# Key turns of the second attention split around the experts, and weight splits moved

## What was changed

Four of the eight key turns now stand before the experts, in pairs behind shared up blocks, and four after the experts, in pairs behind the shared up blocks of the second half; `shared_up` takes one of its two products at a time, and the first product of the second block goes ahead of the counts of the second half. The first two weight splits move into the expert loop and behind it, the next four to later slots of the attention, and SyncE's order follows.

```diff
@@ -369,13 +369,13 @@
             for e in (2, 3, 4, 7):
                 weights1(e)
             max_rows(0)
+            max_rows(1)
             sp.wait_ge(w_lo, 3)
             weights1(5)
-            max_rows(1)
             max_rows(2)
+            max_rows(3)
             sp.wait_ge(w_lo, 6)
             weights1(6)
-            max_rows(3)
 
             sp.wait_ge(disp1_in, 16 * 2 * NT)
             sp.wait_ge(tab_ok, 1)
@@ -661,9 +661,9 @@
                 k_high(t)
             ex0(1)
             sh_tanh(0, 1)
+            k_evac(0)
             sh_tanh(0, 2)
-            for t in range(0, NT, 2):
-                k_evac(t)
+            k_evac(2)
 
             def xd_evac(e):
                 act.wait_ge(xdT_ps, e + 1)
@@ -695,11 +695,13 @@
                 if e + 1 < E:
                     h_tanh(e + 1)
                 oe_evac(e)
+                if e in (E - 3, E - 2):
+                    split_high(e - (E - 3))
 
             for m in range(HC):
                 sh_tanh(1, m)
                 if m < 2:
-                    split_high(m)
+                    k_evac(4 + 2 * m)
 
             def misc_evac(key, dst, src):
                 n = USE[key]
@@ -767,8 +769,7 @@
             q_split(6)
             q_split(7)
             q_evac(6)
-            split_high(2)
-            split_after = {3: 3, 6: 4, 9: 5}
+            split_after = {5: 2, 9: 3, 12: 4, 15: 5}
             for i in range(NSLOT):
                 u, c = divmod(i, 3)
                 exp_t(u, c)
@@ -1026,9 +1027,9 @@
             slots0(1)
             k_low(range(2, NT))
             swiglu_shared(0, 1)
+            k_evac(1)
             swiglu_shared(0, 2)
-            for t in range(1, NT, 2):
-                k_evac(t)
+            k_evac(3)
             v.memset(bias3[:, :], 0.0).then_inc(zeros_ok, 1)
             residual(0, 2, 4, sho_ps, 1, xs_ok)
 
@@ -1048,10 +1049,13 @@
             for e in range(E):
                 if e + 1 < E:
                     swiglu_expert(e + 1)
+                if e == E - 1:
+                    split_low(0)
+                    split_low(1)
             for m in range(HC):
                 swiglu_shared(1, m)
                 if m < 2:
-                    split_low(m)
+                    k_evac(5 + 2 * m)
             dve.wait_ge(sh_ok, HC * NP2)
             dve.wait_ge(zero_out, 16 * 2)
             dve.wait_ge(zero1_out, 16 * E)
@@ -1156,7 +1160,7 @@
             for n in range(6, LEAD):
                 nat_max(n)
             q_evac(7)
-            split_after = {1: 2, 4: 3, 7: 4, 10: 5}
+            split_after = {7: 2, 10: 3, 13: 4, 16: 5}
             for i in range(NSLOT):
                 u, c = divmod(i, 3)
                 if i + LEAD < NSLOT:
@@ -1321,7 +1325,7 @@
                                   k == 0, k == KC - 1)
                 last.then_inc(lg0_ps, 1)
 
-            def shared_up(p, m):
+            def shared_up(p, m, c):
                 n = HC * p + m
                 pe.wait_ge(x1T_ok, KC * (p + 1))
                 pe.wait_ge(sw_in, 16 * 5)
@@ -1333,11 +1337,12 @@
                 elif p > 0:
                     pe.wait_ge(h0_ok, E)
                     pe.wait_ge(sh_ok, n - 1)
-                for c, w in enumerate((sw1_sb, sw3_sb)):
-                    for k in range(KC):
-                        last = mm(ps[:, up_bank(p, m) + c, :], w[:, k, m * P:(m + 1) * P], xT[:, k, 512 * p:512 * p + 512],
-                                  k == 0, k == KC - 1)
-                last.then_inc(sh_ps, 1)
+                w = (sw1_sb, sw3_sb)[c]
+                for k in range(KC):
+                    last = mm(ps[:, up_bank(p, m) + c, :], w[:, k, m * P:(m + 1) * P], xT[:, k, 512 * p:512 * p + 512],
+                              k == 0, k == KC - 1)
+                if c == 1:
+                    last.then_inc(sh_ps, 1)
 
             def count(i, o):
 
@@ -1371,6 +1376,8 @@
                     pe.wait_ge(lg0_ok, NP2)
                 elif t == 1:
                     pe.wait_ge(cum0_ok, NP2)
+                elif t == NT // 2:
+                    pe.wait_ge(oe0_ok, E)
                 elif t % 2 == 0:
                     pe.wait_ge(ktb_act, t // 2)
                 else:
@@ -1385,20 +1392,22 @@
             sums_back(3)
             x1_turn(0)
             logits0(0)
-            shared_up(0, 0)
+            shared_up(0, 0, 0)
+            shared_up(0, 0, 1)
+            x1_turn(1)
             cum0(0)
-            x1_turn(1)
             logits0(1)
+            shared_up(0, 1, 0)
             cum0(1)
-            shared_up(0, 1)
-            shared_up(0, 2)
+            shared_up(0, 1, 1)
             k_turn(0)
             k_turn(1)
+            shared_up(0, 2, 0)
+            shared_up(0, 2, 1)
+            k_turn(2)
+            k_turn(3)
             for j in range(4):
                 shared_down(0, j)
-                if j < 3:
-                    k_turn(2 * j + 2)
-                    k_turn(2 * j + 3)
 
             def misc_take(key):
                 n = USE[key]
@@ -1435,7 +1444,7 @@
                 pe.wait_ge(h0_ok, e + 1)
                 if e == 0:
                     pe.wait_ge(w2_in, 16 * (E + 1))
-                    pe.wait_ge(ktb_act, NT // 2)
+                    pe.wait_ge(ktb_act, 2)
                 if e >= 1:
                     pe.wait_ge(oe0_ok, e)
                 for m in range(HC):
@@ -1451,8 +1460,13 @@
                 if e + 1 < E:
                     expert_up(e + 1)
                 expert_down(e)
-            for m in range(HC):
-                shared_up(1, m)
+            for m in range(2):
+                shared_up(1, m, 0)
+                shared_up(1, m, 1)
+                k_turn(4 + 2 * m)
+                k_turn(5 + 2 * m)
+            shared_up(1, 2, 0)
+            shared_up(1, 2, 1)
             for j in range(4):
                 shared_down(1, j)
 
@@ -1461,7 +1475,7 @@
                 if i == 0:
                     pe.wait_ge(ktb_dve, NT // 2)
                 elif i == 1:
-                    pe.wait_ge(oe0_ok, E)
+                    pe.wait_ge(ktb_act, NT // 2)
                 elif i % 2 == 0:
                     pe.wait_ge(q_act, i // 2)
                 else:
```

## The computation

```python
x = x + tanh(g_xattn[0]) * wkv(w, u, layernorm(x), ctx)              # a scan
x = x + tanh(g_ffn[0])   * moe0(layernorm(x))                        # the change acts from here
x = x + tanh(g_xattn[1]) * attention(layernorm(x), ctx, ctx)         # 16 heads, causal
x = x + tanh(g_ffn[1])   * moe1(layernorm(x))                        # top 2 of 8, clipped gating

def moe0(x):                                # 1024 rows of 256, 8 experts, 128 rows each
    eidx, gate = top1(softmax(x @ Wg))
    xd = rows of x, sorted by expert        # dispatched through a scratch tensor
    oe = (silu(xd @ W1[e]) * (xd @ W3[e])) @ W2[e]
    shared = (silu(x @ sw1) * (x @ sw3)) @ sw2
    return gate * oe[row of x] + shared
```

## Where the time went without the edit

| | |
|---|---|
| median of 3 runs | 347.69 us (347.56 to 350.46) |
| profiled execution, its own time | 346.22 us |
| its span in the profile | 344.5 us |
| TensorE busy | 251.7 us, 73% |
| VectorE busy | 223.3 us, 65% |
| ScalarE busy | 137.6 us, 40% |
| mean granted TensorE clock | 0.876 of full speed |

### Profiler output for the unedited kernel

One profiled execution on the slowest core, in us unless ns is written; L12 is line 12 of the kernel. 1 busy time (PEld: TensorE's weight loads), 2 busy tenths in 40 slices (PEclk: granted clock), 3 DMA queues, 4 the chain that ended last, 5 costly groups with the idle time before them and its releaser, 6 DMA issues.

```text
span 344.5 us, 5973 instructions
## 1 busy us (share of the span) xinstructions
PE 251.7 (73%) x1948; PEld 169.9 (49%) x1956; DVE 223.3 (65%) x560; ACT 137.6 (40%) x257; POOL 98.1 (28%) x149
## 2 busy tenths in 40 slices
PE   0799378787899997688677877854119999999700
PEld 0589264356899943533233434333005666666400
DVE  6899986835222239898779773545835777777316
ACT  1452434024022232326656445543003766666400
POOL 6100121550022220531001005054420555666520
PEclk9999858699899999888999988896557999999865
DMA  6999999940006015700200201011124123210146
GB/s 180 303 392 392 313 362 379 349 155 32 4 24 219 29 60 177 275 0 3 89 5 0 94 3 63 2 62 37 64 73 123 53 84 93 88 49 39 38 139 227
DMA packets 36589, 43.70 MB, mean 127 GB/s; under 512 B 7371, under 2 KB 28406, under 8 KB 36560
## 3 DMA queue, kind: packets, MB, share of 16 engines
q1 hardware_dynamic: 30864, 37.18, 32.8%
q0 software_dynamic: 2640, 6.12, 4.9%
q10 hardware_dynamic: 3056, 0.02, 0.5%
HBM read 25.44 MB, written 18.94 MB: 129 GB/s over the span
## 4 chain that ended last, share of the span: by engine, by line
PE 54%; DVE 26%; DMA 6%; issue 6%; ACT 2%; SPq 2%; POOL 2%; DVEq 0%; POOLq 0%; ACTq 0%
PE ps L1254 42%; DVE arena L1075 5%; PE ps L1476 3%; PE ps L1480 3%; DVE st L858 2%; DVE xn L868 2%; DMA arena<-made 2%; PE ps L1644 1%; PE ps L1671 1%; DMA x_sb<-in_x 1%; DVE arena L905 1%; DVE arena L906 1%; DMA disp<-wts,sidx 1%; PE ps L1379 1%; DVE bias L1032 1%
## 5 line engine op out<-in xcount | busy, mean ns | idle before, releaser
L1254 PE MATMUL ps<-wts,arena 128*128 (+1 forms) x324 | 66.8, 344 | 2.0 <-issue 0.8
L1254 PEld LDWEIGHTS ps<-wts,arena 128*128 128x128 f16 (+1 forms) x324 | 36.3, 114 | 18.2 <-issue 1.5
L587 ACT ACTIVATE arena<-ps 128x256 f16<-128x256 f32 (+2 forms) x58 | 29.2, 506 | 32.9 <-PE ps L1644 19.0
L471 POOL TENSOR_SCALAR rs<-mv 128x2 f32<-128x2 f32 (+1 forms) x12 | 2.5, 210 | 113.1 <-DVE mv L861 113.0
L1075 DVE TENSOR_REDUCE arena<-ps 128x4 f32<-128x1024 f32 (+1 forms) x24 | 28.7, 1218 | 8.9 <-PE ps L1480 8.9
L732 ACT ACTIVATE arena<-ps 128x1024 f32<-128x1024 f32 x24 | 24.4, 1022 | 15.4 <-PE ps L1480 15.1
L559 POOL DMA_INDIRECT made<-arena x23 | 22.8, 992 | 23.0 <-ACT arena L821 22.2
L1254 PE MATMUL ps<-arena,wts 128*128 128x128 f32 x192 | 24.3, 286 | 3.5 <-DVE x_sb L938 3.5
L1254 PE MATMUL ps<-xT,sw_sb 128*128 128x512 f32 x48 | 25.5, 692 | 0.0
L1254 PEld LDWEIGHTS ps<-arena,wts 128*128 128x128 f32 x192 | 23.6, 202 | 3.7 <-issue 3.7
L1039 DVE SCALAR_TENSOR_TENSOR arena<-arena,ps 128x384 f32<-128x384 f32 x8 | 4.4, 555 | 25.1 <-ACT arena L674 25.1
(11 more groups left out here) (222 smaller groups left out, 526.8 us busy)
## 6 DMA issues: line engine op xcount, KB each, us to landing
disp<-zrow SPq DMA_DIRECT2D x9, 1040.0 KB, 13.4
wts<-in_L_ffn_W SPq DMA_DIRECT2D x16, 352.0 KB, 7.3
wts<-in_L_ffn_gate_up_proj SPq DMA_DIRECT2D x8, 512.0 KB, 4.5
arena<-made SPq DMA_DIRECT2D x12, 256.0 KB, 3.8
arena<-disp SPq DMA_DIRECT2D x23, 130.0 KB, 2.1
wts<-in_L_ffn_W SPq DMA_DIRECT2D x8, 256.0 KB, 6.9
wts<-in_L_ffn_down_proj SPq DMA_DIRECT2D x8, 256.0 KB, 4.6
xn<-disp SPq DMA_DIRECT2D x4, 260.0 KB, 3.7
```

Of the source, the lines that this page charges most:

```text
L587: a.activation(dst, src, ACT.Copy).then_inc(done, 1)
L1254: return t_.matmul(o, lhsT=l, rhs=r, start=start, stop=stop)
```

## Measured

Run time went down by 2.8%.

| | before | after |
|---|---|---|
| median, first comparison (10 runs each) | 348.08 us (345.18 to 352.25) | 338.62 us (336.41 to 344.03) |
| ratio with its 95% interval | | 0.9718 [0.9677, 0.9759] |
| median, changed kernel run again (17 and 6 runs) | 347.23 us (343.75 to 351.66) | 342.18 us (337.93 to 344.43) |
| ratio with its 95% interval | | 0.9806 [0.9713, 0.9898] |
| profiled execution, its own time | 346.22 us | 341.61 us |

What follows compares the result with a forecast made beforehand. One chain around the experts was taken to bound the kernel: TensorE's blocks and its waits for VectorE. Terms -2.4 - 1.8 - 2.5 - 0.7 + 1.8 - 0.8 = -6.4 us, 0.7 us given back: 342.0 us, range 338.0 to 346.0 us.

Steps and rivals of the forecast that it cites:

- The clearing: Before the experts: VectorE can clear the bias rows while the down products run, not ahead of the residual add; -2.5 us.
- Half a shared block in the idle time before the counts: Before the experts: half a shared block fills TensorE's 2.42 us idle time for the second one-hot matrix; -2.4 us.
- The key turns in front: Before the experts: three pairs of 0.89 us leave the down products, one returns, one hides behind the gating; -1.8 us.
- The key turns behind the experts: Behind the experts: two pairs of key turns stand on TensorE's path within the 11.85 us stretch; +1.8 us.
- The slow start: First 24 expert matmuls: a shorter idle gap may spare their slow start, up to 1.5 us, of which 0.7 counted.
- Transfers of the dispatched rows: At the experts: some of the early gain may run into these transfers; 0.7 us given back.
- The splits in the attention: Attention: the early low part, 1.66 us on the chain, moves to later slots; half counted, -0.8 us.

## Review

### Why the prediction was right, and where its sizes were off

The change made the kernel 2 to 3% faster: 348.08 to 338.62 us (ratio 0.9718 [0.9677, 0.9759]) in one comparison, 347.23 to 342.18 us (0.9806 [0.9713, 0.9898]) when it was repeated. The forecast was 342.0 us, 338.0 to 346.0 us, by a shorter path to the experts. The main cause is among those it gave: ahead of the experts TensorE no longer waits for two pieces of VectorE's work, a clearing of the bias rows (its last gap fell from 3.45 to 1.11 us) and a one-hot matrix (2.42 us of idle time, now filled). A kernel that has only these two corrections, with all key turns and weight splits where they were, reached the attention's first row maximum, VectorE's first instruction on its scores, at 142.00 us, the changed one at 142.04, the kernel before at 148.67, and took 0.9752 [0.9680, 0.9825] of the time before.

Point by point, with times from the start of the logits of the second half of the rows to the first expert matmul (28.62 us before, 21.14 us after; 21.43 in a second profile of the changed kernel, so a size here is good to about 0.3 us). In the kernel before these logits are

```profile
58.90 1.95 PE L1254 MATMUL ps<-wg_sb,xT 128*128 128x8 f32 x16 [1.65 <-ACT xT L587]
```

- The clearing, forecast -2.5 us: moved alone in the kernel before, it gave 26.38 us, so -2.24 us. Put back on the path in the changed kernel it cost 3.1 us of idle time, 0.5 us more than its row of 2.62 us.
- Half a shared block in the idle time before the counts, forecast -2.4 us: added to the moved clearing it gave 23.04 us, so -3.34 us; put back behind the counts in the changed kernel, it cost 2.50 us. The blocks ran at different clocks meanwhile: the half block took 2.49 us in one profile of the changed kernel and 3.62 us in the other.
- The key turns in front, forecast -1.8 us: the rest, from 23.04 to 21.14 us, is -1.90 us; two pairs of 0.89 us each.
- The key turns behind the experts, forecast +1.8 us: the stretch there grew from 11.87 to 13.77 us, +1.90 us. The move that gives the change its name therefore gives and costs the same, within 0.3 us. What it did was to leave VectorE free for the clearing, which one moved statement does as well.
- The slow start, of which the forecast counted 0.7 us: the first 24 expert matmuls went from 4.36 us behind a gap of 3.45 us to 2.92 us behind a gap of 1.11 us, -1.44 us, and -1.63 us with the second 24 (7.28 to 5.65 us). With the gap made 4.20 us by the clearing put back, the first 24 took 5.17 us. This term was sized too small by half.
- Transfers of the dispatched rows, for which 0.7 us were given back: they ended no wait of TensorE there. In all profiles VectorE's residual add ended the last wait before the experts.
- The splits in the attention, forecast -0.8 us: this step failed as far as the last row maximum. With the old slots put back, the 10th to 18th of the 24 maxima took 20.52 us against 19.95, and the 21st to 24th took 7.60 us against 8.01. Of the two low parts that left the early maxima, one came back between the last ones: 0.16 us net. What the move does behind the last maximum the clock hides.

Up to the attention 148.67 - 142.04 = 6.63 us were gained, where the forecast had 4.9 us (-2.4 - 1.8 - 2.5 - 0.7 + 1.8 + 0.7). Against the terms above stands that the second half's logits came 0.6 us later, since the first shared block took 6.41 against 5.83 us. That belongs to the execution and not to the change: the same kernel's block took 5.09 us in its second profile. The order of the counts and the second turn of x, swapped along with the change, cost nothing: the logits came 2.83 us after the end of this block before and 2.82 us after.

What stays open is the rest between the 6.6 us that the traces show and the 9.5 us between the medians of the first comparison; the repeat shows 5.1 us by the medians and 6.7 us by the ratio, whose interval holds the 6.6. The changed kernel alone ran from 336.41 to 344.43 us, so that its second median lies within 0.2 us of the forecast is in part luck; before the attention the forecast was too small by 1.7 us, and in the attention too large. No run at either end of that range has a profile; where the profiles differ with equal code, it is for the most part in the attention: a stretch with the same 59 matmul records took from 4.80 us at a granted clock of 1.00 to 7.80 us at 0.50, and the last stretch of the attention from 41.1 to 44.2 us. Whether the change shifts how often the clock falls there is not shown. The eight profiles point to neither side: the first of these stretches took 4.80, 6.01, 6.06 and 7.80 us with the attention's splits in their old slots, and 5.99, 7.13, 7.14 and 7.80 us with them moved.

### What to carry to other kernels

When a wait is put down to an instruction, read also what stands ahead of that instruction on its engine: here the wait was put down to a residual add, and a clearing ahead of it in VectorE's order, which could have run much earlier, held the experts. Price a gap of TensorE as the gap and the slow restart behind it (here up to 2.25 us more than the gap). Before moving work across a stage, set the price on the other side against the gain, and test whether moving one statement gives the same.

### What the runs showed of the hardware

TensorE's granted clock was at 1.00 through the expert matmuls that followed 1.11 us of idle time, and 0.77 over the first 7.28 us of experts that followed 3.45 us of idle time; after 4.20 us it was 0.55 over 5.23 us, close to the lower of its two levels (1.2 of 2.4 GHz), and 1.00 behind that. The Trainium skill, "TensorE: Matmul & The Clock Gate", section "What's actually happening", says that the throttled state is the default and activity releases it; the traces agree as far as these three gaps go.

The clock also fell inside the attention: in the changed kernel to 0.54, after 5.58 us in which TensorE had been busy for 3.20 us, while in the kernel before the same 3.20 of 5.58 us were followed by 1.00. Equal work in the stretch just ahead thus does not settle the clock, and single runs of the changed kernel differ by over 2%.

The clearing's row says 2.62 us, and starts 0.56 to 0.59 us after the instruction before it for no reason that the profile shows. Put on the path it cost 3.1 us of TensorE's idle time, close to row and gap together (3.18 to 3.21 us); its row alone would have priced it 0.5 us too low.
